# A two-layer graph kernel: dense products head by head, two-plane adds, clearing on ScalarE, block numbers in PSUM

## The diff under test

- The dense products go head by head (16 passes of 25 blocks) instead of in passes of three heads, and the attention values of a pass are spread into two PSUM banks in turn instead of three.
- The first four counts are done before the first turn.
- `add0` adds both tables of a window with one instruction over two planes.
- The clearing in the turns moves from VectorE to ScalarE.
- After the dense work, TensorE issues the sums and the block sums ahead of the next turn's scores, and PSUM banks of the block outputs are assigned anew.
- In layer 1, `picks` compares with block numbers kept in PSUM bank 0 as f32 instead of an int16 tile in SBUF, and the relation coefficients move to bank 5.

```diff
-PASSES = [(w, heads) for w in range(NW) for heads in ((0, 1, 2), (3, 4, 5), (6, 7))]
-PRODUCTS = [(n, b, j, h) for n, (w, heads) in enumerate(PASSES) for b in range(NB) for j, h in enumerate(heads)]
+PASSES = [(w, h) for w in range(NW) for h in range(H)]
+PRODUCTS = [(n, b) for n in range(len(PASSES)) for b in range(NB)]
+SPREAD_AT = 9
+BEFORE = 4
...
-        restT = big[32:32 + H, PLANE:PLANE + NP]
+        sumsT = big[:, AGG - AGG_LO:PLANE + NP].rearrange("p (a n) -> p a n", a=2)
+        block_p = bank(0, CW).rearrange("p (b e) -> p b e", b=CB)
...
+            def clear(t):          # on ScalarE
+                act.wait_ge(s_dn, NPROD)
+                act.wait_ge(s_vm, 5 * sum(1 for start in START if start <= t))
+                act.wait_ge(s_a0, 2 * t)
+                lo, hi = CLEARED[t]
+                nc.scalar.activation(big[:, lo:hi], ones[:, 0:1].to_broadcast([P, hi - lo]), ACT.Copy,
+                                     scale=0.0).then_inc(s_zero, 1)
...
+                sums = bank(1, 4 * W0).rearrange("p (a k w) -> p a k w", a=2, k=2)
                 for k in range(2):
...
-                    for table, part in (
-                            (aggT[:, bass.ds(n0[k], W0)], ps[:, agg_at(k):agg_at(k) + W0]),
-                            (restT[:, bass.ds(n0[k], W0)], ps[32:32 + H, rest_at(k):rest_at(k) + W0])):
-                        nc.vector.tensor_tensor(out=table, in0=table, in1=part, op=ALU.add).then_inc(s_a0, 1)
+                    table = sumsT[:, :, bass.ds(n0[k], W0)]
+                    nc.vector.tensor_tensor(out=table, in0=table, in1=sums[:, :, k, :], op=ALU.add).then_inc(s_a0, 1)
...
-                    if t in CLEARED:
-                        clear(*CLEARED[t])
...
+                nc.vector.tensor_copy(block_p, block_at).then_inc(s_bp, 1)
...
-                                            in1=block_at, op=ALU.is_equal).then_inc(s_xo, 1)
+                                            in1=block_p, op=ALU.is_equal).then_inc(s_xo, 1)
...
                 for t in range(NS):
                     if t:
                         part_sums(t - 1)
+                    if t > DENSE_END:
+                        sums0(t - 1)
+                    if t in START and t > DENSE_END:
+                        block_sums(START.index(t))
                     if t + 1 < NS:
                         scores0(t + 1)
-                    if t in START:
+                    if t in START and t <= DENSE_END:
                         block_sums(START.index(t))
```

More of the change, by code:

```diff
@@ L81 @@
 TURNS = schedule()
[L84 to L93, removed]
 def parts(t):
-    items = TURNS[t]
+    items = TURNS[t][BEFORE:] if t == 0 else TURNS[t]
     a, b = -(-len(items) // 3), -(-2 * len(items) // 3)
@@ L192, in build @@
         cnt = big[:, 0:2 * NP].bitcast(u8).rearrange("p (b d) -> p b d", b=NB)
-        aggT = big[:, AGG - AGG_LO:AGG - AGG_LO + NP]
-        vT = big[0:H, PLANE:PLANE + NP]
-        restT = big[32:32 + H, PLANE:PLANE + NP]
+        sumsT = big[:, AGG - AGG_LO:PLANE + NP].rearrange("p (a n) -> p a n", a=2)
+        aggT = sumsT[:, 0, :]
+        restT = sumsT[0:H, 1, :]
+        vT = h1T[0:H, :]
         hw = big[:, HWAT:HWAT + NB * ROW0].rearrange("p (b f) -> p b f", b=NB)
@@ L411, in build @@
         s_mid = sem("s_mid")
+        s_bp = sem("s_bp")
         s_low = sem("s_low")
@@ L451, in count_bank @@
             return 6 if g < WINDOW_READY and g % 2 else 7
-        EARLY = sum(1 for t in START if t <= DENSE_END)
         def sums_at(p):
-            return 5 * 512 if p < EARLY else (2 + (p % 2 if p < IN_LOOP else p - IN_LOOP)) * 512
+            return (4 if p < IN_LOOP else 2 + p - IN_LOOP) * 512
         def h1_at(p):
-            return 5 * 512 if p < EARLY else 4 * 512 if p < NB - 1 else 6 * 512
+            return (5, 4, 6)[max(0, p - IN_LOOP + 1)] * 512
         def hl_at(p):
-            return 5 * 512 if p < NB - 1 else 7 * 512
+            return (5 if p < NB - 1 else 7) * 512
         def pairs(eng, step):
@@ L492, in gathered0 @@
             return (gi // SL + 1) * 16 * G - (16 * (G - S_LAST) if gi == NS - 1 else 0)
+        DONE = LATE[0] - 1
+        CLEARED = {DENSE_END + 1: (0, NP), DENSE_END + 2: (NP, 2 * NP), DENSE_END + 3: (RINGAT, RHSAT),
+                   DENSE_END + 4: (RHSAT, DSOAT), NS - 5: (DSOAT, MISC), NS - 4: (HWAT, HWAT + DONE * ROW0),
+                   NS - 3: (AGG, AGG - AGG_LO + DONE * P), NS - 2: (PLANE, PLANE + DONE * P)}
+        LAST_CLEARED = ((AGG - AGG_LO + DONE * P, PLANE), (PLANE + DONE * P, HWAT), (HWAT + DONE * ROW0, RINGAT),
+                        (MISC, B * NP))
         CONST_DMAS = 8
@@ L635, in _ @@
             nc.gpsimd.iota(count_i, pattern=[[1, CN]], base=0, channel_multiplier=0).then_inc(s_gset, 1)
-            nc.gpsimd.memset(big[:, 0:PLANE], 0.0).then_inc(s_gset, 1)
+            nc.gpsimd.memset(big[:, 0:HWAT], 0.0).then_inc(s_gset, 1)
             pool.wait_ge(s_gset, 15)
-            nc.gpsimd.memset(restT, 0.0).then_inc(s_gset, 1)
-            pool.wait_ge(s_gset, 16)
             pool.wait_ge(s_edges, 16 * EDGE_DMAS)
@@ L777, in dense_sums @@
             def dense_sums(k):
-                n = PRODUCTS[k][0]
-                w, heads = PASSES[n]
-                if k == last_of_pass(n):
+                n, b = PRODUCTS[k]
+                if b == NB - 1:
+                    w, h = PASSES[n]
+                    rows = slice(32 * (h % 4), 32 * (h % 4) + 32)
                     act.wait_ge(s_dn, k + 1)
[L782 to L787, removed]
+                    nc.scalar.copy(dso[rows, h // 4, w * DW:w * DW + DW], bank(6, DW)[rows]).then_inc(s_ev, 1)
+            def clear(t):
[5 more added lines that the diff above has]
+                                     scale=0.0).then_inc(s_zero, 1)
             def root_b(p):
@@ L857, in _ @@
                         root_b(START.index(t))
+                    if t in CLEARED:
+                        clear(t)
                 part_sums(NS - 1)
@@ L1090, in _ @@
             general = dve.value_load(flag[0:1, 0:1], min_val=0, max_val=1)
-            dve.wait_ge(s_gset, 17)
+            dve.wait_ge(s_gset, 16)
             dve.wait_ge(s_sv, 3)
@@ L1114, in add0 @@
                 dve.wait_ge(s_agg, gi + 1)
+                sums = bank(1, 4 * W0).rearrange("p (a k w) -> p a k w", a=2, k=2)
                 for k in range(2):
                     if gi or k:
-                        dve.wait_ge(s_a0, gi * 4 + 2 * k)
-                    for table, part in (
-                            (aggT[:, bass.ds(n0[k], W0)], ps[:, agg_at(k):agg_at(k) + W0]),
-                            (restT[:, bass.ds(n0[k], W0)], ps[32:32 + H, rest_at(k):rest_at(k) + W0])):
-                        nc.vector.tensor_tensor(out=table, in0=table, in1=part, op=ALU.add).then_inc(s_a0, 1)
+                        dve.wait_ge(s_a0, gi * 2 + k)
+                    table = sumsT[:, :, bass.ds(n0[k], W0)]
+                    nc.vector.tensor_tensor(out=table, in0=table, in1=sums[:, :, k, :], op=ALU.add).then_inc(s_a0, 1)
             def high_one_hot(g):
@@ L1141, in product @@
             def product(k):
-                n, b, j, h = PRODUCTS[k]
-                w = PASSES[n][0]
+                n, b = PRODUCTS[k]
+                w, h = PASSES[n]
                 if b == 0:
-                    dve.wait_ge(s_vl, SPREADS.index((n, j)) + 1)
+                    dve.wait_ge(s_vl, n + 1)
                 if k % (NPROD // NW) == 0:
@@ L1149, in product @@
                     dve.wait_ge(s_dn, k - RING + 1)
-                nc.vector.scalar_tensor_tensor(out=ring[:, k % RING, :], in0=bank(2 + j, DW),
+                nc.vector.scalar_tensor_tensor(out=ring[:, k % RING, :], in0=bank(2 + n % 2, DW),
                                                scalar=hw[:, b, ROWF + h:ROWF + h + 1],
@@ L1188, in places1 @@
                     op=ALU.mult).then_inc(s_v1, 1)
[L1191 to L1199, removed]
             def late_outputs():
@@ L1259, in _ @@
                                                op0=ALU.mult, op1=ALU.add).then_inc(s_ids, 1)
+                nc.vector.memset(bank(1, 2 * W0, 2 * W0), 0.0)
                 one_hot0(0)
@@ L1266, in _ @@
                 dve.wait_ge(s_sv, 4)
+                for g in range(BEFORE):
+                    high_one_hot(g)
+                    if g:
+                        count(g - 1)
                 for t in range(NS):
@@ L1298, in _ @@
                 places1(0)
+                nc.vector.tensor_copy(block_p, block_at).then_inc(s_bp, 1)
                 for lo, hi in LAST_CLEARED:
-                    clear(lo, hi)
+                    nc.vector.memset(big[:, lo:hi], 0.0).then_inc(s_zero, 1)
                 nc.vector.memset(mark[:, 0:1], 0.0).then_inc(s_l0, 1)
@@ L1373, in select1 @@
                     out=sel1[:, s], in0=oh1[:].unsqueeze(2).to_broadcast([P, G, B, W1]),
-                    in1=bank(1, G * B).rearrange("p (t b) -> p t b", t=G).unsqueeze(3).to_broadcast([P, G, B, W1]),
```

(47 more changed lines are left out.)

## The computation

```python
h = max(layernorm(x), 0)
hw = (h @ W).reshape(n, 8, 16)                       # layer 0
e = leaky_relu(a_src[src] + a_dst[dst], 0.2)         # per edge and head
alpha = softmax of e over the edges of one dst
x = x + segment_sum(hw[src] * alpha, dst) + bias0
h = max(layernorm(x), 0)                             # layer 1
W_rel = einsum('rb,bdf->rdf', w_comp, weight)
agg = segment_sum(h[src] * edge_weight, etype * n + dst)
x = x + relu(einsum('rnd,rdf->nf', agg, W_rel) + bias1 + h @ loop_weight)
```

## Where the time went without the edit

| what | value |
| --- | --- |
| median of 3 runs | 1722.64 us |
| the profiled execution, its own time | 1725.64 us |
| its span | 1723.8 us |
| PE, TensorE matmuls, busy | 1339.5 us (78%) |
| PEld, TensorE weight loads, busy | 821.6 us (48%) |
| DVE, VectorE, busy | 1223.2 us (71%) |
| ACT, ScalarE, busy | 660.5 us (38%) |
| POOL, GpSimd, busy | 1223.3 us (71%) |
| granted TensorE clock, mean | 0.864 |
| chain that ended last | POOL 40%, issue 15%, DVE 9%, PE 4% |

### Profiler output for the unedited kernel

How to read it: one execution, slowest core, us unless ns; L and a number is a source line. 1 busy time by engine, 2 the same in 40 slices (tenths; PEclk the granted TensorE clock), 3 DMA queues, 4 the chain that set the end, 5 groups by cost and what they waited for, 6 DMA issues and landing times.

```text
span 1723.8 us, 28369 instructions
## 1 busy us (share of the span) xinstructions
PE 1339.5 (78%) x8020; PEld 821.6 (48%) x8020; DVE 1223.2 (71%) x2844; ACT 660.5 (38%) x1707; POOL 1223.3 (71%) x1277
## 2 busy tenths in 40 slices
PE   4267788888888888653898887888878888788886
PEld 2123332323333333332566665666656666566665
DVE  7578898787899798765776666566665656566663
ACT  3478776877511112222432223232233322333221
POOL 3377777777777677752777777777777777777774
PEclk8677799878989899755899999899989999999998
DMA  3333333333333233321332223322233222332231
GB/s 108 76 72 75 75 76 75 74 74 75 76 72 79 67 77 79 76 64 27 83 80 75 72 74 83 78 75 73 73 83 78 74 72 75 83 78 73 72 77 46
DMA packets 144216, 128.17 MB, mean 74 GB/s; under 512 B 54323, under 2 KB 122675, under 8 KB 144052
## 3 DMA queue, kind: packets, MB, share of 16 engines
q0 software_dynamic: 40192, 86.90, 20.7%
q1 hardware_dynamic: 103428, 39.31, 8.7%
q10 hardware_dynamic: 432, 0.07, 0.0%
HBM read 120.92 MB, written 5.22 MB: 73 GB/s over the span
## 4 chain that ended last, share of the span: by engine, by line
POOL 40%; issue 15%; DVE 9%; PE 4%; SPq 2%; DMA 1%; DVEq 1%; ACT 1%; POOLq 0%; ACTq 0%
POOL work L661 40%; DVE big L1150 5%; PE ps L1635 1%; SPq L540 1%; DVE big L1121 1%; SPq L538 1%; PE ps L1595 1%; DVEq L1113 1%; DMA w_sb<-vtab 1%; SPq L536 0%; PE ps L1623 0%; DVE work L1106 0%; PE ps L1584 0%; PE ps L1602 0%; ACT ohT L746 0%
## 5 line engine op out<-in xcount | busy, mean ns | idle before, releaser
L661 POOL DMA_INDIRECT work<-table,src_i x706 | 685.5, 971 | 258.8 <-issue 214.8
L652 POOL DMA_INDIRECT work<-table,src_i x550 | 522.0, 949 | 218.5 <-issue 165.6
L1752 PE MATMUL ps<-keep,work 128*128 128x384 bf16 x2525 | 455.9, 332 | 2.0 <-DVE work L1387 1.3
L1765 PE MATMUL ps<-work 128*128 128x128 f32 x1616 | 241.8, 313 | 144.2 <-DMA work<-table,src_i 136.3
L1752 PEld LDWEIGHTS ps<-keep,work 128*128 128x128 bf16 x2525 | 252.6, 103 | 149.5 <-issue 8.9
L1635 PE MATMUL ps<-big 128*17 128x512 f32 x800 | 279.9, 672 | 52.5 <-DVE big L1150 47.9
L1765 PEld LDWEIGHTS ps<-work 128*128 128x128 f32 x1616 | 226.9, 223 | 170.7 <-issue 166.4
L1150 DVE SCALAR_TENSOR_TENSOR big<-ps,big 128x512 f32<-128x512 f32 x400 | 273.3, 742 | 2.8 <-PE ps L1623 1.6
L1408 DVE TENSOR_TENSOR big<-big,ps 128x128 f32 x404 | 116.4, 288 | 199.8 <-PE ps L1765 158.4
L898 ACT ACTIVATE ohT<-typ_f,row_f 128x128 f32<-128x128 int32 x202 | 70.0, 394 | 395.9 <-PE ps L1740 379.2
L1387 DVE TENSOR_TENSOR work<-selfs,proj 128x640 bf16<-128x640 int16 x250 | 117.0, 488 | 53.6 <-PE ps L1752 46.5
(11 more groups left out here) (187 smaller groups left out, 1465.8 us busy)
## 6 DMA issues: line engine op xcount, KB each, us to landing
work<-table,src_i POOLq DMA_INDIRECT x1256
typ_f<-typ_r SPq DMA_DIRECT2D x202, 64.0 KB
dstb<-dst_r SPq DMA_DIRECT2D x138, 64.0 KB
w_sb<-vtab SPq DMA_DIRECT2D x552, 1.0 KB
dstb<-src_r SPq DMA_DIRECT2D x101, 64.0 KB
table<-big SPq DMA_DIRECT2D x5, 360.0 KB, 3.8
out<-work SPq DMA_DIRECT2D x25, 64.0 KB
table<-keep SPq DMA_DIRECT2D x23, 64.0 KB
```

Source lines behind the costliest of these rows:

```text
L652: nc.gpsimd.indirect_dma_start(out=g0[:, gi % SL, t, :], out_offset=None, in_=table0, in_offset=bass.IndirectOffsetOnAxis(ap=src_i[:, tile ...
L661: nc.gpsimd.indirect_dma_start(out=g1[:, s, t, :], out_offset=None, in_=table1, in_offset=bass.IndirectOffsetOnAxis(ap=src_i[:, gi * G + t ...
L1752: last = mm(cols((6 + s % 2) * 512, 3 * D), ohx[:, c % OHS, j, :], split[:, b].rearrange("p k c -> p (k c)"), start=(b == 0), stop=(b == N ...
L1765: last = mm(cols((2 + s % 2) * 512 + t // S1 * B * W1, B * W1), g1[:, s, t, :], sel1[:, s % 2, t].rearrange("p b w -> p (b w)"), start=(t ...
```

## Forecast, written ahead of the run

The prediction took GpSimd's stream of row gathers to bound the kernel in both layers. From 1722.6 us it took 17 (layer 1), 12 (gap between layers) and 3 (dense stage), giving about 1691 us, range 1670 to 1717.

## On the chip

New time over old: 1.0068, so slower.

The changed kernel takes 1733.62 us (median of 6 runs, 1729.86 to 1734.97) against 1721.35 us before (6 runs, 1716.88 to 1723.73). The ratio is 1.0068, with a 95% interval of 1.005 to 1.0086: about 12 us slower, where 31 us faster was forecast.

A forecast was written before the change was run, and what follows sets the result against it.

The forecast's parts named there:

- The step that failed: Dense products of layer 0: the head-by-head order itself has the same products and costs nothing.
- Layer 1, forecast 17 us: Layer 1's comparison with block numbers: f32 in PSUM no longer holds GpSimd up; 706 gathers save up to 29 ns each.
- The longer comparison: VectorE in layer 1: grows to about 0.76 us, some 1.6 us more per group of five, fitting into waiting and idle time.
- The gap between the layers, forecast 12 us shorter: GpSimd's 44.04 us idle between layers: clearing off VectorE, two adds instead of four and earlier sums take off 12 us.
- Moving the clearing to ScalarE: Between the layers: VectorE loses a clearing of 2 to 3 us in most turns, counted within the gap's 12 us.
- Fewer waits in the dense stage, forecast 3 us: Dense stage: fewer adds and counts done ahead free some of GpSimd's waits for messages, 3 us.
- The strongest way to the other side: Layer 1: longer comparisons push 101 groups' chains 0.5 us past the gathers' 8.9, adding 50 us, near 1741; slower: chance 0.09.

## Review

### Why the prediction was wrong

**The main cause.** The change sums the dense products of layer 0 head by head, where three heads alternated before. The two matmuls of a product write 17 rows of PSUM that start at 32 times (head modulo 4). Matmuls of different row groups run at the same time, those of one head one after another: six that stood ready took 1.05 to 1.21 us with three heads and 2.75 us with one, and the 800 of them kept TensorE busy for 280 us before and 371 us after. A product now costs TensorE about 0.9 us (2.75 for three), above VectorE's 0.74, so TensorE sets the pace of the dense stage, the messages fall behind and GpSimd, whose gathers bound the kernel, waits 33.4 us for them instead of 8.2. The proof is in the order. In the changed kernel, pairs of heads that alternate block by block brought it from 1733.6 to 1692.9 us; the same pairs in runs of five blocks took 1718.2, and with all 25 blocks of one head and then the other 1741.2, with the same passes, spreads and evictions in all three. From the other side, the kernel before with its products head by head, with the spreads and evictions that go with that but no other part of the change, lost 53 us (1770.3 against 1717.6).

The Trainium skill, "TensorE: Matmul & The Clock Gate", "Part 3: Packing small matmuls — row/col tiling", says that small matmuls which use different 32-wide tiles of the array run concurrently, and gives 2.38 times for three tiles by column, with 32 output rows and 512 columns. This case agrees where the matmuls stood ready: 2.75 over 1.21 us is 2.3 times for three heads, and over 1.05 us 2.6 times, here with 17 output rows. Over the whole dense stage the gain is 371 over 280 us, 1.3 times, as the products came no faster.

**The step that failed** was the sentence that the head-by-head order "has the same products and costs nothing". It priced a product by counting it and put the lost overlap at nothing. The runs showed 91 us more of busy TensorE, the last gather of layer 0 23.8 us later, and 41 us for the whole kernel when two heads alternate again. The page before had the evidence: a group with 800 x 672 ns = 538 us of matmuls but 280 us of busy time overlaps 1.9 times, and TensorE was busy 85% of the dense stage even so. With that overlap gone there was no room.

**Layer 1, forecast 17 us: right in size, not in the reason given.** Reading the block numbers from PSUM took the mean gather from 971 to 947 ns, and layer 1 runs 15.3 us shorter; the operand put back into SBUF alone cost 18 us. The forecast blamed the short type of the operands. The trace of the changed kernel speaks against that: 18 of 44 gathers that began during a f32 instruction of VectorE with both inputs in SBUF took over 970 ns, but none of 89 that began during a f32 instruction of the same size with one input in PSUM, and 6 of 323 during the comparison with one input in PSUM. So the place of the inputs decides, as far as these rows go; no run moved the type or the place alone. The Trainium skill, "SBUF — State Buffer", "Who interferes with whom", says that a VectorE instruction with two SBUF inputs contends with a GpSimd instruction that reads SBUF, since its second input comes through their shared read interface. The direction agrees with 970 against 947 ns. The page calls the shared ports an exclusive lock; the delay seen here is small, 0.12 us for a gather beside two comparisons of together 0.88 us (1.06 us instead of 0.94), and the longest gather beside one took 1.25 us. The longer comparison (815 ns against an estimate of 760) fitted in, as forecast: TensorE's waits for gathered rows shrank from 136 to 96 us but did not vanish.

**The gap between the layers, forecast 12 us shorter: 45.1 us instead of 44.0.** The gap depends on how far the messages lag when the gathers end, and the slow dense stage filled that lag again. It also seems to have a ceiling: of the seven kernels whose gathers waited 8 to 61 us for messages, six had gaps of 44.0 to 45.7 us, and the seventh is the one with clearing back on VectorE. That the ceiling is the four groups of buffers by which the gathers may run ahead was not tested. With heads alternating in pairs, and hardly a wait for messages, the gap was 30.7 us, 13 shorter. Moving the clearing to ScalarE, which the forecast counted as a gain, is none: it stands ahead of the copy that TensorE waits for, and putting it back on VectorE made the gap 39.9 us and the kernel 1728.9 us instead of 1733.6. What shortens the gap must be in the cheaper adds, the earlier sums and a smaller lag; these were not taken apart.

**Fewer waits in the dense stage, forecast 3 us:** 25 us more in the changed kernel, 8 us less with alternating pairs.

With the one term repaired, the sum held: all the rest of the change with alternating pairs measured 1692.9 us, where 1691 had been forecast for the whole. Part of that is luck, since the layer 1 term rested on the wrong reason and the gap term counted the clearing with the wrong sign. The strongest way to the other side had been sought in layer 1's chain of longer comparisons; it lay in layer 0's TensorE order.

### What to carry to other kernels

Where matmuls with few output rows write to PSUM, let consecutive ones start at different groups of 32 rows. Two in turn were enough here, since VectorE could not deliver faster; regrouping this loop "head by head" made the same instructions cost TensorE a third more in all and over twice as much where they stood ready. Before pricing a reorder, compare count x mean with the group's busy time. The ratio was 1.9 with three heads in turn, 1.8 with two and 1.3 with one head after itself, so here 1.3 meant no overlap between products, and what lay above it hung on the order. A shorter instruction is no aim in itself: the comparison that takes 815 instead of 487 ns wins, since it leaves GpSimd's gathers alone, and a clearing moved to an idle engine costs if it stands ahead of a copy that others wait for.

### What the runs showed of the hardware

- Matmuls of different groups of 32 PSUM rows overlap, and more groups overlap more: at the full clock six that stood ready took 1.05 to 1.21 us with three heads in turn, 1.89 with two and 2.75 with one. Over the dense stage, where VectorE's 0.74 us for each product holds them back, two heads come close to three: 285 us busy for the 800 matmuls against 280, and 371 to 374 with one.
- It is the row group that is taken, not only the address: beside a product in flight at most three of the four row groups of another PSUM bank were begun (46 of 46 turns), without one all four (23 of 23).
- From 400 to 700 us the granted clock was 1.00 in the slower, changed kernel, 0.90 before and 0.94 with alternating pairs; before the change TensorE had idle time between the matmuls, after it hardly any. The higher clock did not make up for the lost overlap.
- Clearing by an activation on ScalarE costs what it does on VectorE: 2.92 us for 3280 columns, against 2.79 by VectorE's memset.
- An undisturbed gather takes 0.94 us and comes after 0.30 us of issue. The mean was 946 to 951 ns in layer 0 of all eight kernels, and in layer 1 970 to 971 with the comparison's inputs both in SBUF and 947 to 950 with one in PSUM.
